# Embedding, recurrent layer and first router in one block, with mixing folded into two weight matrices

## The chip, the cores and the metric

One NeuronCore of a Trainium2 chip runs the whole program. The metric is device microseconds of that core, lower is better. Engines are named as in the profile: PE (TensorE), PEld (its weight loads), DVE (VectorE), ACT (ScalarE), POOL (GpSimd), SP (SyncE, which only issues transfers here); a q behind a name is that engine's sequencer.

## The reference

The model is two layers over 4 sequences of 1024 tokens with 256 channels, all float32. The change touches the embedding, the recurrent layer and the first router:

```python
y = emb[x] + pos_enc
h = alpha * ((y - mean(y)) / (std(y, ddof=1) + 1e-6) + beta)
x = layernorm(h);  xs = x shifted by one token (zero first)
K = (x*mk + xs*(1-mk)) @ Wk.T      # V with mv, Wv; R with mr, Wr
wkv = recurrence over tokens of (decay W, bonus U, K, V)
h = h + (sigmoid(R) * wkv) @ Wo.T
logits = layernorm(h) @ W_router + b_router      # then top 2 of 8 experts
```

After that come 72 tiles of routed expert work, 16-head attention, and a second routed layer of 8 experts. They stay as they are.

## The kernel before

The program is a series of blocks. In a block each engine runs its own queue in program order and waits on semaphores; a block ends with a barrier of all engines (helper line 47). `h`, 128 tokens by 256 channels per tile, 32 tiles, stays in SBUF throughout.

`embed` (line 87) gathers the 32 tiles with 32 indirect transfers issued by POOL (line 141). Per sequence of 8 tiles DVE adds positions (178), takes statistics (170, 173), standardises (189) and adds beta (191); POOL multiplies by alpha (151); ACT takes the square roots (158). Then DVE takes the statistics of the result for all four sequences, and the block ends.

`rwkv` (line 210) begins with the loads of its four weight matrices and five channel vectors. It goes sequence by sequence. For each sequence ACT normalises 8 tiles (398), PE turns them so that channels lie on partitions (346), ACT copies the turned 512-token pieces to SBUF (407), and DVE makes the three token mixes for k, v and r (450 to 455, `mix_in`). PE projects (359): 2 halves of channels (`d`) by 3 kinds by 2 pieces of 512 tokens, each a sum of two matmuls into one of two PSUM banks; ACT copies each out (419, 421). The recurrence of a half (`recurrence`, 459 to 497) is 15 DVE instructions on 128x1024, three of them scans, with six functions of ACT in between (`wkv_exps`, 296) and two more for a reciprocal (`guess_inverse`, 311). PE then multiplies by Wo (371) and DVE adds to `h` (503). The order of each queue is written out by hand in `turn`; the middle two sequences are a hardware loop. On ACT a turn is:

```python
wkv_exps(act, b, 0)
take_projected(act, b, 1, (0, 1, 2))
guess_inverse(act, b, 0)
if not last:
    normalise(b + 1)
    take_turned(b + 1)
    take_projected(b + 1, 0, (0, 1))
wkv_exps(act, b, 1)
```

`route` (line 587) is the router's block: statistics (639, 642), normalising on DVE (651), turning (695), logits (707), a bias (661). SP stores the normalised rows to DRAM (628) for the experts and then issues the sixteen 512 KB loads of expert weights (`load_experts`, 578); the block can't end before SP has issued them. Then `dispatch_top2` (793) turns logits into slots on DVE, `slot_table` (712) and `experts` (857) follow; the experts' first steps wait for the weights.

Of the kernel before, what the change touches and what calls it, by code (L numbers as in the profile page):

```python
# [19 lines left out]
P = 128  # L20
# [7 lines left out]
E = 8  # L28
# [58 lines left out]
def embed(nc, st, tok_ids, emb, pos, alpha, beta, constants):  # L87

    h, ident, mv, rstd, off = st["h"], st["ident"], st["mv"], st["rstd"], st["off"]
    with ExitStack() as ctx:
        sb, pb, sem = allocators(nc, ctx)
        tok_idx = sb("em_tok_idx", [P, NT], I32)
        pos_sb = sb("em_pos", [P, TB * D], F32)
        alpha_all = sb("em_alpha", [P, D], F32)
        beta_all = sb("em_beta", [P, D], F32)
        stats = sb("em_stats", [P, NT * 6], F32)
        y_mv = sb("em_mv", [P, NT * 2], F32)
        dev = sb("em_dev", [P, NT], F32)  # L100
        rec = sb("em_rec", [P, NT], F32)
        var = sb("em_var", [P, NT], F32)
        idx_in = sem("em_idx_in")
        const_in = sem("em_const_in")
        later_in = sem("em_later_in")
        rows_in = [sem(f"em_rows_in{b}") for b in range(B)]
        own = sem("em_own")
        ident_made = sem("em_ident")
        mv_ready = sem("em_mv_ready")
        dev_ready = sem("em_dev_ready")  # L110
        shifted = sem("em_shifted")
        h_ready = sem("em_h_ready")
        var_ready = sem("em_var_ready")
        h_dev_ready = sem("em_h_dev_ready")
        block = ctx.enter_context(nc.Block())

        def sequence(b):
            return h[:, b * TB * D:(b + 1) * TB * D]

        def tiles(a):  # L120
            return a.rearrange("p (n d) -> p n d", d=D)

        def for_all(v):
            return v[:, :].unsqueeze(1).to_broadcast([P, TB, D])

        @block.sync
        def _(sp):
            sp.dma_start(tok_idx[:, :], tok_ids).then_inc(idx_in, 16)
            sp.dma_start(tiles(pos_sb[:, :]), pos.rearrange("(n p) d -> p n d", p=P)).then_inc(const_in, 16)
            sp.dma_start(alpha_all[:, :], alpha.partition_broadcast(P)).then_inc(const_in, 16)  # L130
            sp.dma_start(beta_all[:, :], beta.partition_broadcast(P)).then_inc(const_in, 16)
            for name, values in constants:
                sp.dma_start(st[name][:, :], values).then_inc(later_in, 16)
            sp.wait_ge(later_in, 16 * len(constants))

        @block.gpsimd
        def _(pool):

            pool.wait_ge(idx_in, 16)
            for n in range(NT):  # L140
                pool.indirect_dma_start(out=h[:, n * D:(n + 1) * D], out_offset=None, in_=emb,
                                        in_offset=bass.IndirectOffsetOnAxis(ap=tok_idx[:, n:n + 1], axis=0),
                                        ).then_inc(rows_in[n // TB], 16)

            pool.memset(ident[:, :], 0.0).then_inc(ident_made, 1)
            pool.wait_ge(ident_made, 1)
            pool.affine_select(out=ident[:, :], in_=ident[:, :], compare_op=ALU.not_equal, fill=1.0, base=0,
                               pattern=[[-1, P]], channel_multiplier=1).then_inc(ident_made, 1)
            for b in range(B):
                pool.wait_ge(shifted, b + 1)  # L150
                pool.tensor_tensor(tiles(sequence(b)), tiles(sequence(b)), for_all(alpha_all), ALU.mult).then_inc(h_ready, 1)
            pool.wait_ge(ident_made, 2)

        @block.scalar
        def _(act):
            for b in range(B):
                act.wait_ge(mv_ready, b + 1)
                act.activation(dev[:, b * TB:(b + 1) * TB], y_mv[:, 2 * b * TB + 1:2 * (b + 1) * TB:2], ACT.Sqrt,
                               scale=D / (D - 1.0)).then_inc(dev_ready, 1)
            act.wait_ge(var_ready, 1)  # L160
            act.activation(dev[:, :], var[:, :], ACT.Sqrt).then_inc(h_dev_ready, 1)

        @block.vector
        def _(dve):
            s = Steps(dve, own)

            def statistics(b, to):

                for n in range(b * TB, (b + 1) * TB):
                    last = dve.bn_stats(stats[:, n * 6:(n + 1) * 6], h[:, n * D:(n + 1) * D])  # L170
                s.step(last)
                for n in range(b * TB, (b + 1) * TB):
                    last = dve.bn_aggr(to[:, n * 2:(n + 1) * 2], stats[:, n * 6:(n + 1) * 6])
                return last

            def place(b):
                dve.wait_ge(rows_in[b], 16 * TB)
                s.step(dve.tensor_tensor(sequence(b), sequence(b), pos_sb[:, :], ALU.add))
                statistics(b, y_mv).then_inc(mv_ready, 1)

            def standardise(b):

                dve.wait_ge(dev_ready, b + 1)
                cols = slice(b * TB, (b + 1) * TB)
# [10 lines left out]
            for b in range(B):  # L195
                if b < B - 1:
                    place(b + 1)
# [2019 lines left out]
```

## Time and profile before

| What | us |
|---|---|
| median of 3 runs | 2047.3 (2045.08 to 2047.36) |
| profiled execution | 2045.9 |
| its span, first to last instruction | 2044.3 |
| busy in the span: PE, DVE, ACT, POOL | 1586.1, 1321.4, 957.1, 406.3 |
| `embed` | about 0 to 91 |
| `rwkv` | about 91 to 374 |
| `route` | about 374 to 422 |
| first expert step | 473 |

Read it so: the span is one execution; 1.6 us lie around it. All that the change touches is in the first 440 us. A row of the timeline gives start, duration, engine, line, operation, output and inputs; instructions of one kind that follow each other are merged with a count.

### The profile page before, as it was taken

How to read it: one execution, taken by the hardware profiler on the slowest of the kernel's cores; microseconds unless marked ns; L12 is line 12 of the kernel's file. 1: busy time of each engine (PE TensorE's matmuls, PEld its weight loads, DVE VectorE, ACT ScalarE, POOL GpSimd, SP SyncE). 2: the span in 40 equal slices, each digit the busy share in tenths (PEclk: the TensorE clock that was granted, in tenths of full speed). 3: DMA queues.
4: the chain of work that ended last, by engine and by line, in shares of the span. 5: the costliest groups of instructions: out<-in, count | busy, mean ns of one | idle time of the engine just before them, and what ended most of it. 6: DMA issues, size and time to landing. Idle time of an engine off the chain costs nothing. (4 is left out here: it accounts for less than half of the span.)

```text
span 2044.3 us, 30432 instructions
## 1 busy us (share of the span) xinstructions
PE 1586.1 (78%) x8582; PEld 905.4 (44%) x8592; DVE 1321.4 (65%) x2576; ACT 957.1 (47%) x1236; POOL 406.3 (20%) x645
## 2 busy tenths in 40 slices
PE   0056553657999976898999999999999996438992
PEld 0023322657999973452333232332333226428992
DVE  5779989653444435557888787888888816472223
ACT  0144443202444435554777676776777771103440
POOL 7300000002555541001111111111111200003550
PEclk9978676757999998898999999999999998558996
DMA  4000000342222227661222223332222132501225
GB/s 116 21 0 0 0 0 0 103 144 76 70 70 71 69 63 196 143 148 39 51 49 51 51 53 55 64 70 51 50 50 55 67 114 79 197 0 50 72 69 180
DMA packets 88347, 143.45 MB, mean 70 GB/s; under 512 B 19636, under 2 KB 49076, under 8 KB 88052
## 3 DMA queue, kind: packets, MB, share of 16 engines
q1 hardware_dynamic: 71144, 91.79, 18.3%
q0 software_dynamic: 17072, 50.09, 7.9%
q8 instruction: 61, 1.00, 0.2%
q14 instruction: 70, 0.57, 0.1%
HBM read 87.30 MB, written 48.50 MB: 66 GB/s over the span
## 5 line engine op out<-in xcount | busy, mean ns | idle before, releaser
L1864 DVE TENSOR_REDUCE mx<-at_pr 128x2 f32<-128x512 f32 x960 | 607.7, 685 | 96.6 <-PE at_pr L1752 96.3
L1831 ACT ACTIVATE at_ex<-at_pk 128x1024 f32<-128x1024 f32 x512 | 496.4, 1021 | 187.1 <-PE at_pk L1766 183.5
L1752 PE MATMUL at_pr<-at_k,at_q 96*128 96x512 bf16 x960 | 335.1, 389 | 12.6 <-issue 6.7
L1766 PE MATMUL at_pk<-at_q,at_k 108*128 108x512 bf16 x1024 | 306.9, 383 | 0.9 <-ACT at_ex L1831 0.2
L1776 PE MATMUL at_pv<-at_ex,at_v 128*32 128x512 f32 x2048 | 275.7, 610 | 0.6 <-ACT at_ex L1831 0.6
L934 POOL DMA_INDIRECT x_xin<-xn,x_rows_now x112 | 108.3, 967 | 614.5 <-DVE x_rows_now L1012 581.9
L977 PE MATMUL x_ph<-x_xt,x_w_now 128*128 128x128 f32 x1792 | 221.9, 278 | 0.0
L977 PEld LDWEIGHTS x_ph<-x_xt,x_w_now 128*128 128x128 f32 x1792 | 212.8, 195 | 0.1
L986 PE MATMUL x_py<-l_w_sb,x_hidt 128*128 x896 | 211.9, 380 | 0.0
L1752 PEld LDWEIGHTS at_pr<-at_k,at_q 96*128 96x128 bf16 x960 | 95.5, 100 | 259.0 <-DVE mx L1864 157.8
L1065 ACT ACTIVATE x_w_now<-l_w_sb 128x1024 f32 x112 | 118.2, 1057 | 149.2 <-PEq L47 130.3
L986 PEld LDWEIGHTS x_py<-l_w_sb,x_hidt 128*128 128x128 f32 x896 | 161.9, 191 | 17.7 <-issue 0.4
L1766 PEld LDWEIGHTS at_pk<-at_q,at_k 108*128 108x128 bf16 x1024 | 97.5, 98 | 111.9 <-ACT at_ex L1831 22.6
L941 POOL DMA_INDIRECT y<-x_yout,x_rows_now x112 | 110.8, 990 | 177.5 <-DVE x_rows_now L1012 138.9
L359 PE MATMUL rw_pp<-rw_mix,rw_w 128*128 128x512 f32 x192 | 92.9, 644 | 27.7 <-DVE rw_mix L455 23.2
L1075 ACT ACTIVATE x_hidt<-x_hid 128x512 f32<-128x512 f32 x72 | 45.3, 630 | 145.6 <-DVE x_hid L1024 145.6
L346 PE MATMUL rw_pt<-ident,rw_xn 128*128 128x128 f32 x64 | 15.2, 426 | 117.2 <-ACT rw_xn L398 117.2
L1024 DVE TENSOR_TENSOR x_hid<-x_ph,x_b 128x512 f32<-128x512 f32 x72 | 49.8, 691 | 84.7 <-PE x_ph L977 84.7
L371 PE MATMUL rw_po<-rw_w,rw_out 128*128 128x256 f32 x128 | 39.0, 479 | 80.8 <-DVE rw_out L496 80.8
L1170 POOL TENSOR_TENSOR at_neg<-at_zero,mx 128x32 f32<-128x32 f32 x60 | 15.0, 249 | 424.4 <-DVE mx L1864 424.4
L1037 DVE COPY x_yout<-x_py 128x256 f32<-128x256 f32 x40 | 17.0, 424 | 114.3 <-PE x_py L986 114.3
L1776 PEld LDWEIGHTS at_pv<-at_ex,at_v 128*32 128x32 f32 x2048 | 40.6, 109 | 110.5 <-issue 108.3
(264 smaller groups left out, 1868.1 us busy)
## 6 DMA issues: line engine op xcount, KB each, us to landing
l_w_sb<-in_L_ffn_W SPq DMA_DIRECT2D x32, 512.0 KB, 9.8
qk_groups<-qk_parts SPq DMA_DIRECT2D x32, 384.0 KB, 4.6
at_q<-qk_groups SPq DMA_DIRECT2D x96, 128.0 KB, 4.0
at_k<-qk_groups SPq DMA_DIRECT2D x96, 128.0 KB, 5.8
xn<-g_xn SPq DMA_DIRECT2D x8, 1024.0 KB, 5.0
c_y<-y POOLq DMA_DIRECT2D x16, 512.0 KB, 5.4
contexts<-at_raw POOLq DMA_DIRECT2D x31, 256.0 KB, 3.4
at_v<-v_all SPq DMA_DIRECT2D x16, 272.0 KB, 6.7
```

What stands on the lines that cost most here:

```text
L359: last = pe.matmul(ps_p[:, (k % 2) * CHUNK:(k % 2 + 1) * CHUNK], weight(i, c, d * P, P), mixed(i, c, m * CHUNK, CHUNK), start=(c == 0), st ...
L934: pool.indirect_dma_start(out=slot(xin, c, X4, D), out_offset=None, in_=xn_dram, in_offset=bass.IndirectOffsetOnAxis(ap=rows_now[:, 2 * (c ...
L941: pool.indirect_dma_start(out=y_dram, out_offset=bass.IndirectOffsetOnAxis(ap=rows_now[:, 2 * (c % X8) + 1:2 * (c % X8) + 2], axis=0), in_ ...
L977: last = pe.matmul(ps_h[:, (c % 2) * HID + m * P:(c % 2) * HID + (m + 1) * P], w1_now[:, at:at + P], xt[:, (c % 2) * D + k * P:(c % 2) * D ...
L986: last = pe.matmul(ps_y[:, (c % 2) * CHUNK:(c % 2) * CHUNK + D], hidt[:, (c % 2) * HID + k * P:(c % 2) * HID + (k + 1) * P], w2_sb[:, ds(e ...
L1024: dve.tensor_tensor(by(slot(hid, c, 2, HID)), by(slot(ps_h, c, 2, HID)), b1_all[:, ds(e * HC, HC)].unsqueeze(2).to_broadcast([P, HC, P]), ...
L1065: act.activation(slot(w1_now, c, 2, C * HID), w1_sb[:, ds(e * (C * HID), C * HID)], ACT.Copy).then_inc(w1_ready, 1)
L1752: pe.matmul(ps_r[:, r * CHUNK:(r + 1) * CHUNK], qs[u][0:QROWS, j * S + t * P:j * S + (t + 1) * P], ks[u][0:QROWS, j * S + half * CHUNK:j * ...
L1766: last = pe.matmul(ps_k[:, j * CHUNK:(j + 1) * CHUNK], ks[u][:, j * S + kt * P:j * S + (kt + 1) * P], qs[u][:, j * S + half * CHUNK:j * S ...
L1776: last = pe.matmul(ps_v[32 * j:32 * j + 32, :], vs[u][:, kt * VT + j * VH:kt * VT + j * VH + 32], ex[:, (s % EX) * GH * CHUNK + j * CHUNK: ...
L1831: act.activation(ex[:, at:at + 2 * CHUNK], ps_k[:, pair * 2 * CHUNK:(pair + 1) * 2 * CHUNK], ACT.Exp).then_inc(exp_done, 1)
L1864: dve.tensor_reduce(mx[:, to:to + 2], ps_r[:, r * CHUNK:(r + 1) * CHUNK] .rearrange("p (k c) -> p k c", c=KEYS), AX_X, ALU.max).then_inc(m ...
```

## The change

`embed`, `rwkv` and the first `route` become one block, `front`, without hardware loops. Tokens are handled in half sequences of 4 tiles (`q`, 0 to 7). Standardising, and the router's normalising, go from DVE to ACT; alpha goes from POOL to DVE; square roots become Ln and Exp on ACT. The v and r weights are multiplied once by the mixing vector and by one minus it (8 ACT instructions, 128x256), so that v and r are sums of four matmuls on turned tokens and on turned tokens one step earlier; only k is still mixed on DVE, in pieces of 512. Sequences 2 and 3 are embedded inside the turns of sequences 0 and 1; the router of a sequence is worked in the turn after it. The expert loads move into the block of `dispatch_top2`. Turned tokens are held twice.

The new block takes the place of three calls:

```diff
-        embed(nc, st, a["tok"], a["L0_tok_emb"], a["c_pos"], a["L0_tok_alpha"], a["L0_tok_beta"],
-              [(name, a["c_" + name]) for name, _ in CONSTS])
-        rwkv(nc, st, *(a["L0_attn_" + n] for n in ("W", "U", "time_mix_k", "time_mix_v", "time_mix_r", "Wk", "Wv", "Wr", "Wo")))
+        front(nc, st, a["tok"], a["L0_tok_emb"], a["c_pos"], a["L0_tok_alpha"], a["L0_tok_beta"],
+              [(name, a["c_" + name]) for name, _ in CONSTS],
+              *(a["L0_attn_" + n] for n in ("W", "U", "time_mix_k", "time_mix_v", "time_mix_r", "Wk", "Wv", "Wr", "Wo")),
+              a["L0_ffn_Wr"], a["L0_ffn_br"], xn0)
...
-            route(nc, st, "g0", a["L0_ffn_Wr"], a["L0_ffn_br"], xn0, a["L0_ffn_W1"], a["L0_ffn_W2"], experts0_in)
-            dispatch_top2(nc, st)
+            dispatch_top2(nc, st, a["L0_ffn_W1"], a["L0_ffn_W2"], experts0_in)
```

In it SP issues the token numbers, positions, alpha, beta, the five vectors, the four matrices, the router and the constants, then eight stores of the router's rows as they come. POOL issues the gathers, with its memsets behind the fourth. PE's queue:

```diff
+            def project(b, d):
+                for i in range(3):
                     for m in range(NC):
                         k = d * U + i * NC + m
+                        if i == 0 and d == 0:
+                            pe.wait_ge(mix_ready, b * NC + m + 1)
                         need(pe, kvr_ready, b * (C * U) + k - 1)
+                        terms = ([(weight(0, c, d * P, P), mixed(c, m * CHUNK, CHUNK)) for c in range(C)] if i not in FOLDED else
+                                 [(fold(i, when, c, d * P, P), xt_of(b, c, when, m * CHUNK, CHUNK)) for when in range(2) for c in range(C)])
...
             project(0, 0)
+            for b in range(B):
+                if b > 0:
                     output(b - 1)
                 project(b, 1)
+                if b < B - 1:
+                    for q in range(Q):
+                        turn("X", b + 1, q, xn, xn_ready)
+                if b > 0:
...
+                    route(b - 1)
+                if b < B - 1:
                     project(b + 1, 0)
             output(B - 1)
+            route(B - 1)
```

ACT's queue from the first sequence on (the folds come between `normalise(0)` and `deviation(2)`):

```diff
+            root_h(0)
+            standardise(1)
+            normalise(0)
...
+            deviation(2)
+            root_h(1)
+            normalise(1)
+            take_turned(0)
+            deviation(3)
+            standardise(2)
+            standardise(3)
+            take_projected(0, 0, 0)
+            take_projected(0, 0, 1)
...
+            take_projected(0, 0, 2)
+            for b in range(B):
+                wkv_exps(b, 0)
+                take_projected(b, 1, 0)
+                if b < B - 1:
+                    normalise(2 * b + 2)
+                    normalise(2 * b + 3)
+                take_projected(b, 1, 1)
+                guess_inverse(b, 0)
+                take_projected(b, 1, 2)
+                if b < B - 1:
                     take_turned(b + 1)
+                if b > 0:
+                    for q in (2 * b - 2, 2 * b - 1):
+                        inverse_root(q, r_stat, r_mv, r_log, r_logged, r_rstd, r_root)
+                    for q in (2 * b - 2, 2 * b - 1):
+                        normalise_router(q)
+                    take_routed(b - 1)
...
+                wkv_exps(b, 1)
+                if b < B - 2:
+                    for q in (2 * b + 4, 2 * b + 5):
+                        standardise(q)
+                if b < B - 1:
+                    take_projected(b + 1, 0, 0)
+                    take_projected(b + 1, 0, 1)
+                guess_inverse(b, 1)
...
+                if b < B - 1:
+                    take_projected(b + 1, 0, 2)
+            for q in (HQ - 2, HQ - 1):
+                inverse_root(q, r_stat, r_mv, r_log, r_logged, r_rstd, r_root)
+                normalise_router(q)
+            take_routed(B - 1)
```

DVE's queue from the first scan on:

```diff
+            for b in range(B):
+                recurrence(b, 0)
...
+                sums(b, 0)
+                if b > 0:
+                    add_output(b - 1)
+                divide(b, 0)
+                if b > 0:
+                    scale_r(2 * b - 2)
+                    scale_r(2 * b - 1)
+                if b < B - 1:
+                    mix_in(b + 1, 0)
+                    mix_in(b + 1, 1)
+                if b < B - 2:
+                    place(2 * b + 4)
+                    place(2 * b + 5)
+                recurrence(b, 1)
...
+                sums(b, 1)
+                if b < B - 2:
+                    affine(2 * b + 4)
+                    affine(2 * b + 5)
+                divide(b, 1)
...
             add_output(B - 1)
```

Here `place` adds positions and takes statistics of a half, `affine` adds beta, multiplies by alpha and takes statistics, and `add_output` takes the router's statistics as well; `deviation` and `inverse_root` are a Ln and an Exp on 128x4; the `scale` functions are one to three small DVE instructions. `recurrence`, `sums` and `divide` are the old recurrence cut in three, with the same 15 instructions; the first of the three now waits for k alone.

## Rows read from the trace of the kernel before

**Rows 1.** Windows by stage: length; busy (count) of PE, PEld, DVE, ACT, POOL; clock; DMA.

```profile
0.00:90.00 90.00, 0.00 (x0) 0.01 (x1) 66.04 (x180) 2.36 (x7) 57.33 (x42) 1.00 0.23 66
...
116.75:363.14 246.39, 123.53 (x319) 68.08 (x317) 219.87 (x172) 110.37 (x144) 0.00 (x0) 0.72 0.00 0
...
374.30:416.50 42.20, 31.51 (x192) 31.20 (x192) 25.74 (x105) 10.30 (x21) 0.00 (x0) 0.70 0.58 192
...
422.80:439.20 16.40, 2.07 (x4) 1.17 (x4) 13.15 (x41) 1.51 (x2) 0.00 (x0) 0.50 0.40 136
```

**Rows 2.** Waits of DVE from 91 to 374 us: total, times, longest.

```profile
DVE rw_denom L492 <- ACT rw_inverse L316: 13.0, 4, 3.6
...
DVE rw_dif L450 <- ACT rw_xt L407: 8.9, 3, 4.6
```

**Rows 3.** Timeline of DVE: the first scan, and two neighbouring halves of one turn.

```profile
116.75 2.29 DVE L465 TENSOR_TENSOR_SCAN rw_max<-rw_nw,rw_kvr 128x1024 f32<-128x1024 f32 x1 [5.43 <-ACT rw_kvr L419]
...
221.86 2.29 DVE L465 TENSOR_TENSOR_SCAN rw_max<-rw_nw,rw_kvr 128x1024 f32<-128x1024 f32 x1
...
245.53 2.29 DVE L465 TENSOR_TENSOR_SCAN rw_max<-rw_nw,rw_kvr 128x1024 f32<-128x1024 f32 x1
```

**Rows 4.** Timeline of the embedding: first and eighth gather, then one of each step.

```profile
2.89 1.12 POOL L141 DMA_INDIRECT h<-in_L_tok_emb,em_tok_idx  x1 [2.29 <-DMA em_tok_idx<-in_tok]
...
11.82 0.95 POOL L141 DMA_INDIRECT h<-in_L_tok_emb,em_tok_idx  x1 [0.30 <-issue]
...
14.66 2.29 DVE L178 TENSOR_TENSOR h<-h,em_pos 128x2048 f32<-128x2048 f32 x1 [14.52 <-DMA h<-in_L_tok_emb,em_tok_idx]
...
16.99 2.71 DVE L170 BATCH_NORM_STATS2 em_stats<-h 128x6 f32<-128x256 f32 x8
...
19.74 0.64 DVE L173 BATCH_NORM_AGGREGATE em_mv<-em_stats 128x2 f32<-128x6 f32 x8
20.41 0.21 ACT L158 ACTIVATE em_dev<-em_mv 128x8 f32<-128x8 f32 x1 [18.24 <-DVE em_mv L173]
...
61.01 2.68 DVE L189 TENSOR_SCALAR h<-h,em_mv,em_rec 128x256 f32<-128x256 f32 x8
...
92.70 4.04 ACT L398 ACTIVATE rw_xn<-h,off,rstd 128x256 f32<-128x256 f32 x8
```

**Rows 5.** Timeline of DVE: one sequence's mixes, and one sequence's additions to h.

```profile
149.92 7.26 DVE L455 SCALAR_TENSOR_TENSOR rw_mix<-rw_dif,rw_cols,rw_xt 128x1024 f32<-128x1024 f32 x6
...
272.53 2.47 DVE L503 TENSOR_TENSOR h<-h,rw_po 128x512 f32 x4
```

**Rows 6.** Timeline of PE: one half's projections, and the last output product.

```profile
255.42 10.46 PE L359 MATMUL rw_pp<-rw_mix,rw_w 128*128 128x512 f32 x24
...
363.19 9.19 PE L371 MATMUL rw_po<-rw_w,rw_out 128*128 128x256 f32 x32 [32.39 <-DVE rw_out L496]
```

**Rows 7.** Groups of ACT, 0 to 374 us: busy, mean ns, idle before.

```profile
L419 ACT ACTIVATE rw_kvr<-rw_pp 128x512 f32<-128x512 f32 x32 | 19.0, 596 | 68.6 <-PE rw_pp L359 68.6
...
L300 ACT ACTIVATE rw_new<-rw_new 128x1024 f32<-128x1024 f32 x8 | 8.4, 1055 | 35.5 <-DVE rw_new L467 35.5
```

**Rows 8.** Windows at the start of one half's projections, columns as in rows 1.

```profile
152.00:156.00 4.00, 3.55 (x5) 1.65 (x6) 4.00 (x5) 0.00 (x0) 0.00 (x0) 0.54 0.00 0
156.00:165.00 9.00, 8.61 (x21) 3.48 (x19) 8.93 (x7) 5.55 (x8) 0.00 (x0) 1.00 0.01 3
```

**Rows 9.** Timeline of the router's end and the slot table's start.

```profile
401.59 0.58 SPq L581 DMA_DIRECT2D l_w_sb<-in_L_ffn_W  x1
...
405.12 10.78 PE L707 MATMUL g_pl<-g_w,g_xt 128*128 128x8 f32 x64
...
416.01 0.42 DVE L661 TENSOR_TENSOR logits<-g_pl,g_b 128x256 f32<-128x256 f32 x1 [14.85 <-PE g_pl L707]
...
421.19 0.71 SPq L583 DMA_DIRECT2D l_w_sb<-in_L_ffn_W  x1
...
422.83 0.42 DVE L530 TENSOR_REDUCE d_top<-logits 128x32 f32<-128x256 f32 x1 [6.40 <-PEq L47]
...
439.25 0.20 DVE L749 CAST s_pos_i<-pos 128x64 int32<-128x64 f32 x1 [0.96 <-PEq L47]
```

More of the change, by code:

```diff
@@ L92, in embed, with front @@
+def front(nc, st, tok_ids, emb, pos, alpha, beta, constants, decay, bonus, mix_k, mix_v, mix_r, wk, wv, wr, wo, w_router, r_bias, xn_dram):
+    h, ident, logits = st["h"], st["ident"], st["logits"]
     with ExitStack() as ctx:
         sb, pb, sem = allocators(nc, ctx)
[L94 to L98, printed above, removed]
@@ new lines, in front @@
+        xt = small("xt", 2 * C * (S + 1))
+        xrt = small("xrt", C * S)
+        dif = small("dif", S)
+        mix = small("mix", C * S)
+        kvr = small("kvr", 3 * C * S)
+        run_max, aa, bb = small("max", S + 1), small("aa", S + 1), small("bb", S + 1)
+        keep, new, now, past, numer, denom, inverse = (small(x, S) for x in ("keep", "new", "now", "past", "numer", "denom", "inverse"))
+        gated = small("gated", C * S)
+        shift, tiny, eps = small("shift", 1), small("tiny", 1), small("eps", 1)
@@ L147, in _ @@
[L147 to L151, printed above, removed]
-            pool.wait_ge(ident_made, 2)
[L154 to L161, printed above, removed]
@@ L459, in recurrence, with statistics @@
-            def recurrence(s, b, d):
-                k, v, er = chan(0, d), chan(1, d), chan(2, d)
+            s = Steps(dve, own)
+            def statistics(q, stats, mv, ready):
+                for n in range(HT):
+                    last = dve.bn_stats(stats[:, n * 6:(n + 1) * 6], tile_of(q * HT + n))
+                s.step(last)
+                for n in range(HT):
+                    t = q * HT + n
+                    last = dve.bn_aggr(mv[:, t * 2:(t + 1) * 2], stats[:, n * 6:(n + 1) * 6])
+                last.then_inc(ready, 1)
+                dve.wait_ge(ready, q + 1)
@@ new lines, in place, with scale_y @@
+            def place(q):
+                dve.wait_ge(rows_in[q], 16 * HT)
+                lo = q * HT * D
+                s.step(dve.tensor_tensor(h[:, lo:lo + HT * D], h[:, lo:lo + HT * D], pos_sb[:, (q % 2) * HT * D:(q % 2 + 1) * HT * D], ALU.add))
+                statistics(q, y_stats, y_mv, y_stat)
+            def scale_y(q):
+                dve.wait_ge(y_sd, q + 1)
+                s.step(dve.tensor_scalar_add(few(y_dev, q), few(y_dev, q), 1e-6))
+                s.step(dve.reciprocal(few(y_rec, q), few(y_dev, q)))
+                dve.scalar_tensor_tensor(out=few(y_off, q), in0=y_mv[:, 2 * q * HT:2 * (q + 1) * HT:2], scalar=-1.0,
+                                         in1=few(y_rec, q), op0=ALU.mult, op1=ALU.mult).then_inc(y_scale, 1)
@@ new lines, in scale, with affine @@
+            def scale(q, mv, rstd, off, root, ready):
+                dve.wait_ge(root, q + 1)
+                dve.scalar_tensor_tensor(out=few(off, q), in0=mv[:, 2 * q * HT:2 * (q + 1) * HT:2], scalar=-1.0,
+                                         in1=few(rstd, q), op0=ALU.mult, op1=ALU.mult).then_inc(ready, 1)
+            def affine(q):
+                dve.wait_ge(z_ready, q + 1)
+                hq = h[:, q * HT * D:(q + 1) * HT * D].rearrange("p (n d) -> p n d", d=D)
+                spread = lambda v: v[:, :].unsqueeze(1).to_broadcast([P, HT, D])
+                s.step(dve.tensor_tensor(hq, hq, spread(beta_all), ALU.add))
+                s.step(dve.tensor_tensor(hq, hq, spread(alpha_all), ALU.mult))
+                statistics(q, h_stats, h_mv, h_stat)
@@ L506, in _ @@
+            scale_y(1)
+            scale_h(0)
             dve.wait_ge(decay_ready, 1)
             dve.tensor_scalar_mul(neg_w[:, :], neg_w[:, :], -1.0).then_inc(decay_ready, 1)
[L508 to L521 removed]
```

575 lines of the change are left out of this document (304 added, 271 removed).

## The prediction

> **What bounds the kernel now.** I read the windows by stage first, since the page's average covers stages with different limits and only the first 440 us change. In the recurrent layer VectorE is busy 220 of 246 us, while PE is busy 124 and ScalarE 110 [rows 1]: VectorE sets the pace there. The embedding ahead of it is 90 us in which PE does nothing and VectorE is busy 66 [rows 1], and the router behind it 42 us in which VectorE is busy 26 [rows 1]. So three stages stand in a row, each with idle engines that the others could use. Then the waits of VectorE: only 13.0 us for the reciprocal and 8.9 us for turned tokens inside the layer [rows 2]. The prize is thus overlap of stages, less what VectorE is newly given. The test is one question: when does the slot table begin? Behind it nothing changes.
>
> The sum is made against the profiled execution, 2045.9 us (span 2044.3), 1.4 us under the median of the runs.
>
> **Up to the first scan.** It starts at 116.75 [rows 3]. After: gathers are issued 1.25 us apart and the eighth's data are in by 14.66, 2 us after its issue ends [rows 4]; four tiles are therefore in by 9.7, the second half near 17 (POOL's memsets, about 1, now stand behind the fourth gather), the third and fourth by 29. VectorE's steps for a half: `place` is half of 2.29 + 2.71 + 0.64 plus gaps, 3.1; `affine` two passes of 1.2 and the statistics, 4.3 [rows 4]. Four halves of both are 29.6; two mixes of 2.9 each (four 512-wide instructions each, where four 512-wide additions take 2.47 [rows 5], and gaps) add 5.8; small scalings about 4. From 9.7 that is 49.1. Waits come to it: 1.3 for the first Ln, Exp and scalings, 2.4 for the second half's rows, and about 1.5 where `affine(2)` waits for ScalarE's four tiles at 0.505 [rows 4]. First scan at about **54.5**. The weights, 1 MB more in the first 15 us, are to land by then; if they don't, the stall is a few us.
>
> **Four turns.** The old recurrence of a half takes 23.67 without a stall [rows 3], so 47.2 a turn. Added to or kept in turns: mixes 5.8 (before 7.26 and two differences, 9.7), for sequences 0 to 2; `place` and `affine` of two halves, 14.8, and 2 of scalings, in turns 0 and 1; additions 2.5 with the router's statistics 3.4 and gaps, 6.2, in turns 1 to 3; scalings 0.4. That is 69.8, 76, 59.6 and 53.8: 259 us, against 246 before [rows 1].
>
> Now who makes VectorE wait. PE's work grows: a half's projections were 24 records in 10.46, 0.436 each [rows 6]; now 8 for k and 32 for v and r, 17.4. A piece of v or r takes 3.5 instead of 1.75, only two banks are free, and ScalarE must copy (0.60 [rows 7]) before PE goes on. In ScalarE's queue the copies of v stand ahead of `guess_inverse`, and the copies of the next r ahead of `wkv_exps`. By this order I find: turn 0, the exponentials (1.06 each [rows 7]) start behind the last r copy, some 5 late, the reciprocal waits for v, 4.7, and the mixes for the turned tokens, 2.8 (PE turns after r); turn 1 about 1, as the additions now give cover; turn 2 about 6, nearly all at the second reciprocal, where no `affine` covers the v of the next sequence; turn 3 about 5, where `take_routed` stands ahead of the exponentials (with the router's logits, 5.4, ahead of it in PE). PE's `route` of the last sequence waits for ScalarE's rows with the next `project` behind it, but that one is copied only after the next exponentials, so it costs nothing more. Together **25 us**, of which some 8 come from a low clock: after a pause the granted clock is 0.54, the 1.2 GHz level, and 1.00, 2.4 GHz, only 4 us later [rows 8]. Turns end at 54.5 + 259 + 25 = 338.5.
>
> The bounds of these 25: nothing, if every copy is in time; and about 60, if each v and r piece runs at the low level (twice 3.5, so 7 more at the reciprocal and 7 more at the mixes of a turn, with turn 1's cover absorbing its own). I take 25, since rows show the low level only at the start of a group. The matmuls on tokens one step back read at an odd offset; no row shows PE doing so. Its price lies between nothing and a doubled record on half of v and r, 14 us of PE a sequence; VectorE's differences read such tokens at the pace of its other passes, so nothing.
>
> **Tail.** Output product and last addition, 9.9 after the recurrence ends (as now: 9.19 of PE and the addition behind it [rows 6]); statistics of the last half 1.75; two inverse roots (0.21 for each function [rows 4]) and scalings, 1.5; eight tiles on ScalarE 4; turning and copying the last two pieces 2.4; logits 5.4 (half of 10.78 [rows 9]); copy and bias 0.8. Sum 26. Front ends at 364.5, where it ends at 416.43 now [rows 9]. The stores of rows run beside this.
>
> **Expert loads.** Now they start in the router's shadow; SP issues them in 20.3 us and holds the block 5.5 us past the bias [rows 9]. After, they start with the dispatch, 1.2 after the front (one barrier). Dispatch needs 16.4 [rows 1], SP 20.3, so the block lasts SP's 20.3 and 1.2 to its end: 387. The old hold of 6.4 before the dispatch goes; a hold of about 5 comes inside it. The weights land within 10 us more, and the experts' first step is 35 us away: cover enough; gone, it would cost the shortfall. Slot table at 387.2 instead of 439.25: **52 us gained, 1994**.
>
> At zero I put: the alpha pass off POOL and two fewer loads of tables (off VectorE's path); eight folds on ScalarE, 4 us, behind `place(2)` and `affine(1)` but for 0.7 in the sum of the scalings; eight row stores, and the weights put ahead of the constants on SP, which has nothing else to do until the dispatch wants the constants 300 us later. Without that cover the folds would cost 4. The vanished loop branches give nothing I can see.
>
> **A rule that speaks against it.** Standardising eight tiles takes VectorE 2.68 and ScalarE's same form 4.04 [rows 4], and the change moves 64 tiles that way, 32 us for ScalarE in place of 21. Its 110 in the four turns before [rows 1] is 28 a turn; with the tiles that come in, 8, and the router's copies it is about 40 in a turn of 70, so it has room in sum, and the sum stays 1994. The Trainium skill, "ScalarE: Activation LUTs", Rules for kernel authors, says to give add and mul to VectorE and not to ScalarE; by it these 64 tiles would stay where they are, and moving them would cost up to ScalarE's 32 us, 2026. The trace agrees that VectorE is the faster one per tile.
>
> **Rivals.**
> - *Every copy in time* (14%): 25 less, 1969. For it, ScalarE and PE have room in sum; against, each queue is in order, and already now the reciprocal waits 3.6 at the longest [rows 2].
> - *Waits of 45 to 60* (20%): v at the low clock and ScalarE's order cost more than I see; 2014 to 2029. The 13.0 at the reciprocal now [rows 2], behind v and r copies half as long, speak for it.
> - *The moved tiles land on the path* (6%): ScalarE's in-order queue passes all 32 us on, 2026. Against it: most of these tiles stand behind copies that VectorE needs, at places where VectorE has other work. The skill's rule just named would lead here.
> - *PE becomes the bound* (6%), slower. Per sequence PE has 35 of projections, 9.5 of output, 3.8 and 3.4 of turning and 3.8 of logits, 55 at the full clock. If pauses hold it low, the projections double: 90 a sequence, four times, with 55 ahead and 21 of router behind them, 436 for the front, 71 more than mine: 2065. PE binds once 35 over the granted clock, plus 20, passes the mean turn of 71, at a clock of 0.69, and the sign turns at turns of 85, at 0.54; the four turns before stand at 0.72 with pauses counted [rows 1], but 1.00 within groups [rows 8]. The skill's "TensorE: Matmul & The Clock Gate", HAM oscillation, warns that idle gaps between groups put the array back to half rate. The trace agrees, at 0.54 after a pause.
>
> **How the numbers follow.** My case has 54%; its own range is 1980 to 2010 (waits 12 to 40). All of it and the first two rivals are faster, and the third: 94%, of which I leave 3 for same, as the tail of the second reaches further when its waits meet the odd offset. Slower is the fourth. About 0.2%, 4 us, is what a measurement of this kernel can tell from no change. The range 1972 to 2028 leaves out half of the first rival, the fourth and a corner of the third: under 2 in 10.
>
> **What would show it.** First scan near 54; four turns of about 83, 77, 66, 59; waits of VectorE for the inverse near 10 and for `new` near 10, which were 13.0 and nothing; PE at 0.8 or so from 54 to 338; the bias at 364; SP's last expert load 20 us after the dispatch begins, and the slot table 1 us behind it. Wrong would be: PE without pauses and VectorE waiting for it everywhere (the fourth), ScalarE without pauses (the third), a first scan past 65, or a dispatch block that ends with VectorE.

## The result, and the profile after the change

The changed kernel takes **1982.7 us** (median of 4 runs, 1981.1 to 1984.9) against 2046.2 (4 runs, 2038.9 to 2047.4) beside it on the same chip: a ratio of 0.970, 95% interval 0.967 to 0.972. The profiled execution took 1982.6, its span is 1981.0. The forecast was 1994, range 1972 to 2028.

Windows by stage of the changed kernel, with the columns of [rows 1]: up to the first scan, the four turns, the tail, the dispatch, and all that lies behind.

```profile
0.00:54.70 54.70, 15.88 (x39) 8.28 (x41) 36.60 (x101) 23.31 (x54) 35.72 (x48) 1.00 0.44 128
54.70:335.60 280.90, 205.53 (x586) 115.51 (x585) 250.39 (x321) 142.98 (x232) 0.00 (x0) 0.80 0.03 12
335.60:364.50 28.90, 20.94 (x80) 18.09 (x80) 7.10 (x24) 7.42 (x17) 0.00 (x0) 0.62 0.10 36
365.80:382.20 16.40, 2.08 (x4) 1.18 (x4) 13.15 (x41) 0.23 (x1) 0.00 (x0) 0.50 0.99 332
384.20:1981.00 1596.80, 1401.79 (x8002) 789.38 (x8011) 984.72 (x2065) 822.50 (x1044) 345.80 (x597) 0.91 0.30 79
```

Read the first two rows against [rows 1]. The first scan comes at 54.7 in place of 116.75: the embedding of two sequences has moved into the turns, and the rest runs in halves side by side. The turns are 280.9 long in place of 246.4, with VectorE busy 250.4 of them (89%, and 89% before): they hold more, and are no denser. The tail is 28.9, where the stretch from the last half to the router's bias was about 53. So of the gain up to the slot table 62.0 come ahead of the first scan, 24.4 in the tail and 3.1 behind the bias, and the turns give 34.5 back. Timeline of VectorE, first scan of each turn and the end of the front:

```profile
54.74 2.29 DVE L535 TENSOR_TENSOR_SCAN fr_max<-fr_nw,fr_kvr 128x1024 f32<-128x1024 f32 x1
...
364.06 0.43 DVE L650 TENSOR_TENSOR logits<-logits,fr_b 128x256 f32<-128x256 f32 x1 [12.81 <-ACT logits L377]
365.79 0.42 DVE L655 TENSOR_REDUCE d_top<-logits 128x32 f32<-128x256 f32 x1 [1.30 <-PEq L47]
...
384.21 0.20 DVE L865 CAST s_pos_i<-pos 128x64 int32<-128x64 f32 x1 [2.95 <-PEq L47]
```

The slot table starts at 384.21, 55.0 earlier than in [rows 9]. A second account of the same 55.0 comes from VectorE's windows up to the slot table, busy 337.3 of 439.2 before and 307.3 of 384.2 after:

```profile
0.00:439.20 439.20, 180.20 (x580) 115.40 (x581) 337.34 (x511) 134.75 (x192) 57.60 (x48) 0.78 0.14 45
0.00:384.20 384.20, 244.43 (x708) 143.06 (x709) 307.26 (x485) 173.94 (x304) 35.72 (x48) 0.80 0.14 46
```

So 30 is work that left VectorE and 25 is idle time that closed; both halves matter. In what follows a turn is one sequence's way through the recurrence; a wait for the new exponential is one for `fr_new`, for the inverse one for the reciprocal `fr_inverse`, for turned tokens one for `fr_xt`, all made by ScalarE. The waits of VectorE from 54 to 340 us (total, times, longest), to hold against [rows 2]:

```profile
DVE fr_numer L548 <- ACT fr_new L393: 17.0, 3, 9.8
DVE fr_denom L567 <- ACT fr_inverse L408: 6.3, 2, 4.6
DVE h L578 <- PE fr_po L277: 3.9, 1, 3.9
DVE fr_dif L524 <- ACT fr_xt L367: 1.9, 1, 1.9
```

The row of `fr_po` belongs to the tail; the others are 25.2 in the turns. The largest single one is 9.8, in the last turn. In the timeline of ScalarE there, the last of the turned rows are copied by 309.7; then ScalarE stands 7.15 for the logits, and only then makes the exponential that VectorE has been waiting for.

```profile
309.07 0.60 ACT L374 ACTIVATE fr_xrt<-fr_pt 128x512 f32<-128x512 f32 x1 [0.26 <-PE fr_pt L253]
316.82 0.22 ACT L377 ACTIVATE logits<-fr_pt 128x64 f32<-128x64 f32 x1 [7.15 <-PE fr_pt L290]
316.94 1.05 ACT L393 ACTIVATE fr_new<-fr_new 128x1024 f32<-128x1024 f32 x1
```

### The profile page after: what moved, and what is told of

It is laid out like the page before. It is cut to its first block and busy times, and to the rows that moved or that the text cites. A ratio compares the mean times of both kernels' runs of the same rounds, so it can differ in the third digit from the quotient of the medians.

```text
span 1981.0 us, 30608 instructions
## 1 busy us (share of the span) xinstructions
PE 1646.2 (83%) x8710; PEld 932.4 (47%) x8720; DVE 1292.0 (65%) x2550; ACT 996.4 (50%) x1348; POOL 381.5 (19%) x645
## 5 line engine op out<-in xcount | busy, mean ns | idle before, releaser
L266 PE MATMUL fr_pp<-fr_xt,fr_folded 128*128 128x512 f32 x256 | 120.0, 629 | 32.3 <-ACT fr_kvr L386 32.3
L266 PEld LDWEIGHTS fr_pp<-fr_xt,fr_folded 128*128 128x128 f32 x256 | 51.0, 201 | 101.0 <-issue 63.7
L1156 DVE TENSOR_TENSOR x_yout<-x_py,x_b 128x256 f32<-128x256 f32 x72 | 30.6, 425 | 74.4 <-PE x_py L1107 74.4
```

Source lines behind the costliest of these rows:

```text
L266: last = pe.matmul(ps_p[:, (k % 2) * CHUNK:(k % 2 + 1) * CHUNK], lhs, rhs, start=(x == 0), stop=(x == len(terms) - 1))
```

## The experiments

In each, the first number to read is the start of the slot table in the profile. It came at 384.21 and 383.06 in two profiles of the changed kernel and at 439.25 and 440.64 in two of the kernel before, so a difference under 1.4 us in it tells nothing; the whole time of the kernel before spreads over 2034 to 2054.

**How well it repeats, and the 8 us behind the front.** The span behind the slot table was 1605.1 before and 1596.8 after, though no instruction there is changed. Three runs bear on it: the kernel before once more, the changed kernel once more, and the changed kernel with 45 additions on VectorE put ahead of the first scan.

> The kernel before once more, with a profile. The span behind the slot table was 1605.1 us before and 1596.8 after the change, 8.2 us that the prediction put at nothing. If that is the spread of one program between executions, this run gives another value, anywhere from 1596 to 1608, and its two stages ahead of the slot table stay at 439 within 1 us. If the change itself shortened the stages behind it, this run gives 1605 within 1 us again.

The slot table starts at 440.6, the span behind it is 1611.6, and the time is 2053.8 us (one run).

> The changed kernel once more. The slot table begins at 384 within 1 us, as the front hangs on nothing that varies from execution to execution; the span behind it is between 1593 and 1604, as in the eight profiles of the changed kernel and its variants so far (mean 1598). If the first profile's 1596.8 was a chance value and the kernel before is no slower behind the slot table, some execution here comes to 1605 or more.

The slot table starts at 383.06 and the span behind it is 1598.0; the time is 1982.7 (5 runs, 1979.7 to 1987.8), ratio 0.971 (0.969 to 0.973).

```diff
             affine(3)
+            for _ in range(45):
+                s.step(dve.tensor_tensor(denom[:, :], xt_of(0, 0, 1, 0, S), xt_of(0, 0, 1, 0, S), ALU.add))
             for b in range(B):
                 recurrence(b, 0)
```

> The changed kernel with 45 additions of 128x1024 on VectorE ahead of the first scan (they write a tile that is written again later), so that the slot table begins some 53 to 57 us later, near 439, where the kernel before begins it. It tells what the 5 to 8 us hang on that lie behind the slot table. If they hang on the program (where its tiles, instructions or loops lie), the span behind the slot table stays at 1593 to 1604 and the time is 53 to 57 above the changed kernel's. If they hang on the time from the start (the granted clock, the heat), it is 1605 or more, as before, and the time is 60 or more above.

The first scan comes 56.5 later and the slot table, at 435.25, 51 to 52 later: the 45 steps cost less than their sum, since the r copies hid behind them, and with these a wait of 3.25 for the new exponential and 2.0 of that for the inverse in turn 0. The span behind the slot table is 1595.5, and the time 2034.4 (12 runs), 51.7 above the changed kernel: the late start brings nothing of the 8 back, so the time from the start is not its cause. Windows of attention follow, for the kernel before, its second profile, the changed kernel, its second profile, and the padded one:

```profile
929.60:1674.70 745.10, 734.47 (x4084) 217.30 (x4084) 616.97 (x964) 530.77 (x603) 110.26 (x331) 0.98 0.26 56
```
```profile
934.50:1677.50 743.00, 733.04 (x4084) 217.31 (x4084) 617.12 (x964) 530.98 (x603) 110.34 (x331) 0.98 0.27 56
```
```profile
875.50:1615.00 739.50, 730.17 (x4084) 216.70 (x4084) 617.32 (x964) 530.90 (x604) 108.50 (x331) 0.98 0.26 57
```
```profile
872.80:1614.80 742.00, 733.14 (x4084) 216.94 (x4084) 617.22 (x964) 530.86 (x604) 108.52 (x331) 0.98 0.26 56
```
```profile
925.80:1663.10 737.30, 728.56 (x4084) 216.36 (x4084) 616.74 (x964) 530.70 (x603) 108.52 (x331) 0.99 0.26 57
```

The same 4084 records of PE fill nearly all of each window and take 728.6 to 734.5. What differs is the granted clock. Cut into stretches of 20 us, attention shows 0.56 to 0.64 in the first and then 1.00, but for three places where PE pauses for some 2 us (six profiles read so): behind these the clock falls in one profile and not in another. One of the places, the stretch with the pause and the one behind it, first in the kernel before, then in the changed kernel:

```profile
1109.60:1129.60 20.00, 17.25 (x97) 5.05 (x89) 14.70 (x25) 12.56 (x14) 3.05 (x10) 0.97 0.03 6
1129.60:1149.60 20.00, 20.00 (x103) 5.83 (x106) 15.58 (x26) 11.96 (x15) 2.06 (x6) 0.86 0.57 108
```
```profile
1055.50:1075.50 20.00, 17.56 (x102) 5.35 (x105) 15.57 (x25) 12.20 (x15) 3.05 (x10) 1.00 0.03 7
1075.50:1095.50 20.00, 20.00 (x118) 6.13 (x114) 17.75 (x29) 14.70 (x18) 3.48 (x11) 1.00 0.64 109
```

The pause here is 1.90 in the kernel before, where the clock falls, and 2.44 in the changed kernel, where it doesn't; the padded kernel paused 1.90 there too and kept 1.00. So the length of the pause does not decide. By an estimate from these stretches (one minus the clock, times 20 us, added up over all 37 of them) the low clock costs 15.8 before and 11.2 after, 4.6 of the 5.6 between the two windows. The stage from 30 us behind attention to the second slot table took 126.5 before and 123.4 after; its first 10 us stand at 0.80 and at 1.00, and the product with the output weights that begins there takes 9.38 and 6.21. In eleven profiles this stage is 122.9 to 126.5 long at a clock of 0.59 to 0.61, or 128.2 to 131.8 at 0.54 or 0.55. These two stages, 5.6 and 3.1, are the whole of the 8.3; the others together went 0.4 the other way.

In all twelve profiles with the new front the span behind the slot table lies between 1593.5 and 1603.4 (mean 1598.7). The two of the kernel before, 1605.1 and 1611.6, lie above all of them. By medians on the chip of this comparison (17 runs of before, 5 of after) the gain is 59.3, of which 56.2 is the front: 3 are left there, where the first comparison left 8. In all twelve comparisons with the new front the gain by medians is 0.6 to 9 above what the slot tables give (1.4 less each by the other profile of the kernel before, with its 440.64), and it goes with the chip: 0.6 to 3.9 on one, 2.7 to 6.7 on a second, 5.2 to 9.0 on a third. So most of the 8 is the granted clock in two stages that did not change, and it differs between executions of one program too. Why the clock falls in one execution and not in another, and whether a few us hang on something in the program before, stays open.

**Undoing one part at a time.** The theory is that VectorE sets the pace, and that what idles in it are waits for ScalarE and PE. First the fold is undone; of the edit, PE's side is shown, and VectorE mixes v and r as well:

```diff
-                        terms = ([(weight(0, c, d * P, P), mixed(c, m * CHUNK, CHUNK)) for c in range(C)] if i not in FOLDED else
-                                 [(fold(i, when, c, d * P, P), xt_of(b, c, when, m * CHUNK, CHUNK)) for when in range(2) for c in range(C)])
+                        terms = [(weight(i, c, d * P, P), mixed(i, c, m * CHUNK, CHUNK)) for c in range(C)]
```

> The weights are not folded: VectorE mixes all three kinds in pieces of 512, and v and r are two matmuls again; the order of all queues stays. Theory (the gain is overlap of the stages, the fold is one term in it): VectorE gets 8 mixes of 0.6 more for each sequence, 19 to 20 in all, and waits less for v and for the turned tokens, up to 8 back; 12 to 20 us more than the changed kernel, 1995 to 2003, still 45 to 52 below the kernel before. Rival (the fold is what gave the time): 40 or more above the changed kernel, 2023 and up. Third (the fold costs PE as much as it gives VectorE): within 4 us of the changed kernel.

The time is 1987.0 (4 runs; ratio 0.972, 0.971 to 0.974), and the slot table starts at 387.7, **3.5 to 4.7 later** by the two profiles of the changed kernel, not 12 to 20. VectorE did get its work, 327.8 busy up to the slot table in place of 307.3. Its waits from 54 to 340 us, to hold against the 17.0, 6.3 and 1.9 above:

```profile
DVE fr_numer L537 <- ACT fr_new L386: 9.8, 1, 9.8
DVE fr_denom L556 <- ACT fr_inverse L401: 0.3, 1, 0.3
```

So 20 us of mixing return and 15 of waiting go. In the changed kernel the fold takes work from VectorE, puts 46 on PE (244.4 busy up to the slot table, 198.1 without), and the longer pieces of v and r are waited for. The theory of a VectorE bound failed as I used it: in this kernel the waits that ScalarE and PE cause grew when VectorE's own work shrank. Next, standardising goes back to VectorE:

```diff
-                dve.wait_ge(z_ready, q + 1)
+                for n in range(q * HT, (q + 1) * HT):
+                    last = dve.tensor_scalar(tile_of(n), tile_of(n), y_mv[:, n * 2:n * 2 + 1], y_rec[:, n:n + 1], ALU.subtract, ALU.mult)
+                s.step(last)
```

> Standardising goes back to VectorE (32 tiles, 0.335 each, 10.7 us); the router's normalising stays on ScalarE. Theory (VectorE is the bound, its idle time is waits for the folded pieces): up to the first scan 5.4 more, less a wait for ScalarE of 1.7 and some small steps, first scan near 58; 2.7 more in each of turns 0 and 1, as no wait there hangs on the standardised tiles; 5 to 9 us above the changed kernel, 1988 to 1992. Rival (ScalarE, relieved of 16 us, is on the path): the waits for the new exponential and the inverse shrink, and the time is the changed kernel's or less, 1975 to 1983. The Trainium skill, ScalarE: Activation LUTs, Rules for kernel authors, which gives add and mul to VectorE, stands with the rival.

The time is 1989.2 (4 runs, 1988.4 to 1990.4), and the slot table starts at 391.0, 6.8 to 7.9 later. The first scan, at 58.28, is 3.5 later; turn 0 is only 0.2 longer, as its wait for the new exponential fell from 3.25 to 0.74, and turn 1 is 3.2 longer. The theory holds here: VectorE is busy 10.4 more up to the slot table (317.7), and some 3 of waits went. Last, the embedding of sequences 2 and 3 goes ahead of the turns; VectorE's side of the edit:

```diff
             affine(3)
+            for q in range(4, HQ):
+                place(q)
...
             for b in range(B):
...
-                if b < B - 2:
-                    place(2 * b + 4)
-                    place(2 * b + 5)
```

> The embedding of sequences 2 and 3 goes ahead of the turns, none of it inside them; everything else stays. Theory (VectorE has the same work in either order, and the embedding in the turns only covers waits): first scan 34 later, near 88.5; turn 0 about 64 in place of 78.2 and turn 1 about 65 in place of 75.0, with the waits that turn 2 has now coming up in them; 7 to 12 us above the changed kernel, 1990 to 1995. Rival (the embedding inside the turns is what the change gained, since it fills idle time of VectorE): 25 or more above, 2008 and up. Third (no cover is needed): within 3 us.

The time is 1984.1 (4 runs, 1983.0 to 1986.2), and the slot table starts at 387.9, 3.7 to 4.9 later: between theory and third. Timeline of VectorE, the first scans of turns 0, 1 and 2:

```profile
86.94 2.29 DVE L532 TENSOR_TENSOR_SCAN fr_max<-fr_nw,fr_kvr 128x1024 f32<-128x1024 f32 x1
...
148.43 2.28 DVE L532 TENSOR_TENSOR_SCAN fr_max<-fr_nw,fr_kvr 128x1024 f32<-128x1024 f32 x1
...
213.07 2.29 DVE L532 TENSOR_TENSOR_SCAN fr_max<-fr_nw,fr_kvr 128x1024 f32<-128x1024 f32 x1
```

The first is 32.2 later, and the turns are 61.5 and 64.6 in place of 78.2 and 75.0. The embedding inside the turns saves 4 to 5 by the slot table (1.4 by the medians), as cover for waits: VectorE's waits in the turns are 30.6 without it, against 25.2. That it runs in halves, with ScalarE's and POOL's steps beside it, is kept in this kernel.

**Where the waits come from.** First the copy of the logits goes behind the exponentials:

```diff
                 wkv_exps(b, 1)
+                if b > 0:
+                    take_logits(b - 1)
```

> ScalarE copies the router's logits behind the next exponentials instead of ahead of them; nothing else moves. Theory (what is left of waiting on VectorE comes from the order of ScalarE's queue): the wait for the new exponential in turn 2, 4.0, goes to under 1, and that in turn 3, 9.8, to 2 to 3, since ScalarE stood 7.15 of them at the logits copy; 8 to 11 us less than the changed kernel, about 1973. Rival (ScalarE is late with the router's rows themselves, the logits only end the wait): both waits shrink by under 2, 1980. Second rival (PE sets the pace): the wait moves to the inverse or to the k copies, 1980 to 1984.

The time is 1970.9 (5 runs, 1969.1 to 1976.2; ratio 0.9645, 0.963 to 0.966), and the slot table starts at 373.9, **9 to 10 earlier**. Waits of VectorE from 54 to 340 us:

```profile
DVE fr_denom L572 <- ACT fr_inverse L410: 9.4, 2, 4.7
DVE fr_numer L553 <- ACT fr_new L395: 5.6, 2, 3.3
DVE h L583 <- PE fr_po L277: 5.5, 3, 3.9
DVE fr_dif L529 <- ACT fr_xt L367: 1.9, 1, 1.9
```

In turn 3 the 9.77 became 2.38, by the order of ScalarE's queue alone. In turn 2 the 4.0 went, but 3.0 of it came back at the inverse. On top of this, the router's rows of the last turn are moved back too:

```diff
+                    if b == B - 1:
+                        for q in (2 * b - 2, 2 * b - 1):
+                            normalise_router(q)
+                        take_routed(b - 1)
                     take_logits(b - 1)
```

> As the run with late logits, and in the last turn the router's rows of the sequence before (eight tiles, their turns and copies) also go behind the exponentials. Theory: the last turn's wait for the new exponential goes from 9.8 to under 1, 11 to 14 us less than the changed kernel, about 1969 to 1971, with turn 3 at 53 to 55 in place of 63.1. Rival (PE sets the pace): PE, now later with the router's turns, makes the last output product or the inverse wait instead, and the time is that of the run with late logits or above it.

The time is 1978.3 (5 runs, 1971.2 to 1982.1), and the slot table starts at 377.4, 3.5 later than with the logits alone (7.4 by medians). The wait for the new exponential is gone in turn 3, but a wait of 7.30 for the inverse stands at its end: the router's rows and the logits that PE makes of them are now ahead of the reciprocal in the same queue. The rival was right, at the inverse. Next, again from the run with late logits, ScalarE makes the inverse earlier in two places:

```diff
+                if b == 0:
+                    guess_inverse(b, 0)
                 take_projected(b, 1, 1)
...
                     take_projected(b + 1, 0, 0)
+                    if b == B - 2:
+                        guess_inverse(b, 1)
                     take_projected(b + 1, 0, 1)
```

> From the run with late logits; ScalarE makes the reciprocal ahead of the copies of v, in turn 0 for its first half and in turn 2 for its second, the two places where VectorE waits for it (4.6 and 4.7). Theory (the pace behind these waits is PE's folded pieces, 3.45 each, and ScalarE's order only decides which wait shows them): both waits for the inverse go to nothing, and come back as a wait of 6 to 7 for turned tokens in turn 0 (1.9 now) and one of 3 for the new exponential in turn 3; 0 to 3 us less than the run with late logits, 1968 to 1971. Rival (ScalarE's order alone is the cause): 9 less, 1962.

The time is 1965.6 (6 runs, 1961.4 to 1972.4), and the slot table starts at 368.3, 5.6 earlier than with the logits alone: between the two. Both inverse waits went. In turn 0 most came back, at the turned tokens behind PE's r pieces, where 1.9 became 5.2 and the turn is 1.2 shorter:

```profile
DVE fr_dif L535 <- ACT fr_xt L367: 5.2, 1, 5.2
```

In turn 2 only 0.3 came back, at the next new exponential, and the turn is 4.4 shorter. The next run starts from this one (a line without a sign is unchanged):

```diff
                 wkv_exps(b, 0)
+                take_projected(b, 0, 2)
                 take_projected(b, 1, 0)
...
+                if b < B - 2:
+                    place(2 * b + 4)
...
                 if b < B - 1:
                     mix_in(b + 1, 0)
```

> As the run with the early inverse, and two more moves: ScalarE copies r of a sequence's first half behind that half's exponentials in place of ahead of them, and VectorE places the next half sequences ahead of the mixes, not behind them. Theory: PE can then run ahead of ScalarE where VectorE has other work, and VectorE waits neither for the new exponential of a first half (3.3 in turn 0) nor for the inverse (9.4) nor for turned tokens (1.9); 11 to 15 us less than the run with late logits, 1956 to 1960, and under 5 us of waits in the four turns. Rival (PE's folded pieces bound the turns whatever the order): waits of 8 or more stay, at k's copies, at er or at the turned tokens, and it is 0 to 5 less, 1966 to 1971.

The time is 1969.3 (6 runs, 1962.2 to 1973.3), and the slot table starts at 369.2, 4.7 earlier than with the logits alone and 0.9 later than the run ahead, which is no difference. Turn 0 fell from 77.0 to 69.8, but turns 1 and 2 grew by 2.3 and 5.0: with r late, ScalarE reaches the router's inverse roots late. Timeline of VectorE in turn 2:

```profile
236.06 0.16 DVE L514 SCALAR_TENSOR_TENSOR fr_r_off<-fr_r_mv,fr_r_rstd 128x4 f32<-128x4 f32 x1 [3.73 <-ACT fr_r_rstd L332]
```

It is a tiny instruction, whose wait holds up the mixes behind it. So the late r is kept for the first sequence alone, which has no router beside it. Parts of the edit of the final order:

```diff
+                if b == 0:
+                    take_projected(0, 0, 2)
...
+                    if b == B - 1 and g == 2:
+                        scale_r(HQ - 2)
...
-            load_experts(sp, st, w1, w2, experts_in)
+            load_experts(sp, st, w1, w2, experts_in, range(E // 2))
```

> From the run with the early inverse: for the first sequence alone r is copied behind the exponentials and the next halves are placed ahead of the mixes; the scaling of the last sequence's first half goes between the last additions; half of the expert loads are issued in the slot table's block. Theory: turn 0 is 69 to 70 as in the run with late r (77.0 in the run with the early inverse), the other turns as in the run with the early inverse (74.7, 58.9, 54.8), the tail 2 less, the dispatch 1 less; slot table at 357 to 359, 9 to 11 us less than the run with the early inverse, about 1955. Rival (what is saved in turn 0 comes back as a wait in turn 1, as the late r did there): slot table at 363 to 366.

The time is **1959.0** (5 runs, 1953.3 to 1961.8; ratio 0.958, 0.956 to 0.960), and the slot table starts at 360.05: 8.3 earlier than the run with the early inverse, 1 to 3 short of the theory, since turn 0 took 71.2 with a wait of 2.85 for the inverse left in it. The other turns are 75.0, 58.6 and 55.3 (the last to the start of its last step, as the expectation counts), the tail is 2.0 shorter, and from the dispatch's first step to the slot table it is 16.4 in place of 17.4.

> The final order of queues without the fold: VectorE mixes all three kinds, 19.6 us more. Theory (the fold gained little in the changed kernel because the queues' order gave it back as waits; with those gone it gives its work): the slot table begins 13 to 20 us later than in the final run, and the time is 13 to 20 above it. Rival (ScalarE and PE bound the turns again soon, so the mixes come for little): 2 to 7 above the final run, as in the changed kernel.

The time is 1981.7 (4 runs, 1976.9 to 1988.3), and the slot table starts at 379.5: 19.5 later than the final run, and 22.7 by medians. Windows up to the slot table, the final order with the fold and without it:

```profile
0.00:360.00 360.00, 242.25 (x708) 141.43 (x709) 306.81 (x485) 174.04 (x304) 35.66 (x48) 0.82 0.14 43
```
```profile
0.00:379.50 379.50, 197.82 (x580) 119.61 (x581) 327.63 (x517) 170.95 (x296) 34.56 (x48) 0.75 0.13 41
```

VectorE's 20.8 more stands in the time whole. The same fold was worth 4 in the changed kernel and 20 here. Without the fold the other moves gained 8.2 (387.7 to 379.5), and with it 23 to 24. So what the fold gives depends on whether the queues let PE's longer pieces run beside VectorE's work; which of the moves matters for it is not shown.

## Why the prediction came out as it did

**First scan, 54.5 against 54.74.** Misses cancel, and that is luck. The first four tiles are in at 13.5, not 9.7, as VectorE's first addition shows; the 2.4 for the second half's rows never came; and the work from there to the first scan took 37.9, not 39.4. The 1.5 for ScalarE's tiles was 1.70.

```profile
13.54 1.23 DVE L493 TENSOR_TENSOR h<-h,fr_pos 128x1024 f32<-128x1024 f32 x1 [13.39 <-DMA h<-in_L_tok_emb,fr_tok_idx]
```

The prediction counted the weights only as something that has to land in time. From the end of the fourth gather's issue to this addition, 7.7 to 13.5, the DMA engines had no idle time (share 1.06, 312 GB/s), where in the kernel before they stood at 0.62 from 7.7 to 14.6. That the weights held up the gathers is likely by this; no run shows it.

**Turns, 284 against 280.9.** Work 259 against 255.7, waits 25 against 25.2. By turns 83, 77, 66, 59 against 78.2, 75.0, 64.6, 63.1. The sum of the waits is better than its parts: turn 3's 9.8 at the new exponential, with 7.15 of logits ahead of it, was put at 5; turn 2's 5.7 stands mostly at the new exponential (4.0), and not at the reciprocal; turn 0's 12.5 is 9.7. That the order of ScalarE's queue sets their place is shown by the runs with late logits and an early inverse, in which a wait moved to where the new order puts it. The odd offset, priced from nothing to 14 us, costs nothing: 32 folded records, half of them at that offset, take 14.01 at a granted clock of 1.00, 0.438 each, against 0.436 in [rows 6].

```profile
258.89 14.01 PE L266 MATMUL fr_pp<-fr_xt,fr_folded 128*128 128x512 f32 x32 [1.12 <-ACT fr_kvr L386]
```

**Tail, 26 against 28.9.** The missized terms are the logits, 6.97 for 5.4, and the inverse roots and scalings, 2.9 for 1.5, with a wait of 2.57 for the last root in them, as the first half's scaling stood behind the second half's additions; with that scaling between the additions, in the final run, the tail is 2.0 shorter. The front's end at 364.5 is right by luck as well: the turns are 3.1 under, the tail 2.9 over.

**Expert loads.** SP took 17.6, not 20.3, and the hold inside the dispatch is 2.95, not 5, so the slot table starts at 384.2, not 387.2. With the front at 364.5, as forecast, 55.0 were gained where I said 52.

**"Behind it nothing changes"** failed by 8 us in this comparison, and that, with the 3 of the loads, is the difference between 1994 and 1982.7. The rows put most of it down to the granted clock in attention and in a stage behind it, which changes from execution to execution with the same instructions; the forecast gave it no term. Why the clock falls in one and not in the other is open.

**The rivals.** Every copy in time (1969) didn't come by itself. The final run went below that time with 6 of the 25 still left in its turns, as its tail and dispatch are 3 shorter too. Waits of 45 to 60 didn't come. PE doesn't bind: 0.80 granted over the turns, above the 0.69 that I had as the point. The low clock does show: a group of 32 folded records behind a pause of 3.70 has 0.50 granted in its first 4 us and 0.93 in the rest, and takes 16.87 where 14.01 is the full pace, 2.9 more. The Trainium skill, TensorE: Matmul & The Clock Gate, HAM oscillation, warns of such gaps, and the trace agrees. The price was too small to decide. **The tiles on ScalarE:** the Trainium skill, ScalarE: Activation LUTs, Rules for kernel authors, speaks against moving them. Per tile the trace agrees [rows 4]. For the time it doesn't: with the 32 standardising tiles back on VectorE the kernel was 6.5 slower, as ScalarE had the room (174 busy of 384). The router's 32 tiles were not moved back in any run.

**What the theory missed.** "The prize is overlap of stages" told half. Of 55, 30 are work off VectorE, and the fold's 20.5 and the standardising's 10.4 are enough for all of it; yet the three parts undone by themselves cost only 4 to 8 each, 14 to 18 together, so single costs don't add up to the gain. The fold shows why for itself: its work comes back as waits. The halves, the router inside the turns and the later expert loads were not undone; what they are worth is read from the stages alone.

## What to carry to other kernels

In a block with hand-written queues like this one, taking work off the busiest engine paid only as far as the copies that it then waits for came in time. Look at what stands ahead of each copy in the in-order queue, and move what nobody waits for (here the logits, 10 us for one line moved) behind what someone does. A part's worth is found by undoing it alone, and again after the order is mended: the fold was 4 us in one order and 20 in the other. Where a change ends at a fixed point of the program, compare the start of the next stage in the profiles before the whole times, and where a later stage that did not change differs, look at its granted clock.

## What was not expected of the hardware

The router's 32 small matmuls took 6.97 at a granted clock of 0.50, the 1.2 GHz level, all four times in the changed kernel, though PE was busy throughout. Two of the four as windows, columns as in the first fence, and a third row from the last turn of the run with late logits, where they took 4.71:

```profile
309.80:316.80 7.00, 6.97 (x32) 6.88 (x32) 0.00 (x0) 0.00 (x0) 0.00 (x0) 0.50 0.01 2
356.70:363.70 7.00, 6.97 (x32) 6.87 (x32) 0.00 (x0) 0.00 (x0) 0.00 (x0) 0.50 0.00 0
...
308.40:313.10 4.70, 4.68 (x32) 4.59 (x32) 3.79 (x3) 4.67 (x5) 0.00 (x0) 0.76 0.01 3
```

The first and the third row are the same place in the two kernels, and PE did the same ahead of both: a pause of 7.28, then 16 turns of tokens. What let the clock rise in one and not in the other is not shown.

And attention, with PE busy 98 to 99% of it and no instruction changed, took 737.0 to 745.1 in eleven profiles of these kernels, and 2.1 and 2.5 apart in two profiles of one and the same kernel; the profiles show the difference as a granted clock that falls behind a short pause in one execution and not in another.
